# Decoder layer on one core: all normalizations on GpSimd, new keys and values as three fp32r products, the router turned round in 32 columns, gate weights on SyncE's queue, orders refitted

## The edit

- The 48 normalizations of tiles move from VectorE to GpSimd, behind the power that GpSimd already computes.
- ScalarE rounds the second transposes to fp32r (`x2t_hi`) beside the exact copy, VectorE subtracts for the rest (`x2t_lo`), and likewise for the folded matrices (`qk_hi`, `qk_lo`, `vo_hi`, `vo_lo`). The new keys and values become three fp32r products each.
- The router holds its weights, padded to 32 columns, stationary, and streams 128 tokens into one of four groups of 32 PSUM partitions. The logits come out transposed; ScalarE copies them, TensorE transposes them back.
- `gelu_y` shares a buffer with `tnh`, and `x2t_lo` and `x2t_hi` share those of `xn23` and `x3t`, with the waits that this needs.
- The gate weights `w1` (512 KB) and the router weights are loaded on SyncE's queue, `w1` behind w_xy, no longer on ScalarE's.
- The orders of all four engines are fitted anew around this.

```diff
@@ SyncE
             for part in range(2):
                 sp_eng.dma_start(w_xy_raw[:, part], ...)
+            sp_eng.dma_start(w1[:], w_stage1).then_inc(s_w1, 16)
             sp_eng.dma_start(w_att[:]..., w_att_d[0]).then_inc(s_watt, 16)
             load_context(0)
             sp_eng.dma_start(h_raw[:, 0]..., w_att_d[1]).then_inc(s_wfold, 16)
             sp_eng.dma_start(x_all[:, START[1]:, :], ...).then_inc(s_xrest, 16)
+            sp_eng.dma_start(w_r[:]..., w_router).then_inc(s_wr, 16)
+            load_expert(0)
             load_context(1)
-            load_expert(0)
@@ GpSimd
+            def normalize(n, b):
+                if n == 0 and b > 0:
+                    pool.wait_ge(t_done[0].sem, t_done[0].at(b - 1, C))
+                elif n == 1 and b > 0:
+                    pool.wait_ge(t_done[2].sem, t_done[2].at(b - 1, C))
+                elif n == 2:
+                    pool.wait_ge(t_done[1].sem, t_done[1].at(b, C))
+                pool.wait_ge(ln_rstd[n].sem, ln_rstd[n].at(b, 1))
+                for t in range(TILES[b]):
+                    pool.tensor_scalar(xn[n][:, t, :], x_all[:, START[b] + t, :], mv[:, n, t, 0:1], rstd[:, n, t:t + 1],
+                                      ALU.subtract, ALU.mult).then_inc(ln_done[n].sem, 1)
             inverse_deviation(0, 0)
-            earlier_experts()
+            normalize(0, 0)
+            inverse_deviation(0, 1)
...
@@ ScalarE
-            act.dma_start(w1[:], w_stage1).then_inc(s_w1, 16)
-            act.dma_start(w_r[:]..., w_router).then_inc(s_wr, 16)
+            def round_t2(b, c):
+                w = WIDTH[b]
+                if b > 0:
+                    act.wait_ge(split3.sem, split3.all(b - 1))
+                    act.wait_ge(router_done.sem, router_done.all(b - 1))
+                act.wait_ge(t_done[1].sem, t_done[1].at(b, c + 1))
+                act.activation(x2t_hi[:, c, 0:w], pS[c][:, 0:w], ACT.Copy).then_inc(t2_hi.sem, 1)
+            def take_logits(b):
+                rows = LOGIT * TILES[b]
+                act.wait_ge(router_done.sem, router_done.at(b, 1))
+                act.activation(logits[0:rows, :], pS[0][0:rows, 0:P], ACT.Copy).then_inc(logits_taken.sem, 1)
...
@@ TensorE
             def k_new(b, n):
-                pe.wait_ge(t_taken[1].sem, t_taken[1].at(b, C))
-                product(pS[n][:, 0:WIDTH[b]], lambda k: qk[:, k, chunk(n)],
-                        lambda k: x2t[:, k, 0:WIDTH[b]], knew_done.sem)
+                pe.wait_ge(t_taken[1].sem, t_taken[1].at(b, n + 1))
+                pe.wait_ge(t2_lo.sem, t2_lo.at(b, C))
+                split_product(pS[n][:, 0:w], lambda k: qk_hi[:, k, chunk(n)], lambda k: qk_lo[:, k, chunk(n)],
+                              lambda k: x2t_hi[:, k, 0:w], lambda k: x2t_lo[:, k, 0:w], knew_done.sem)
             def v_new(b, n):
                 for t in range(2 * n, 2 * n + 2):
-                    product(pS[1][:, D * (t % 2):D * (t % 2) + D], lambda k: x2t[:, k, chunk(t)],
-                            lambda k: vo[:, k, :], vnew_done.sem if t % 2 else None)
+                    split_product(pS[1][:, D * (t % 2):D * (t % 2) + D], lambda k: x2t_hi[:, k, chunk(t)],
+                                  lambda k: x2t_lo[:, k, chunk(t)], lambda k: vo_hi[:, k, :], lambda k: vo_lo[:, k, :],
+                                  vnew_done.sem if t % 2 else None)
             def router(b):
-                for t in range(TILES[b]):
-                    product(pS[0][:, E * t:E * t + E], lambda k: x3t[:, k, chunk(t)], lambda k: w_r[:, k, :],
-                            router_done.sem if t == TILES[b] - 1 else None)
+                for k in range(C):
+                    for t in range(TILES[b]):
+                        last = pe.matmul(pS[0][LOGIT * t:LOGIT * t + LOGIT, 0:P], w_r[:, k, :], x3t[:, k, chunk(t)],
+                                         start=(k == 0), stop=(k == C - 1))
+                last.then_inc(router_done.sem, 1)
+
+            def logits_transpose(b):
+                rows = LOGIT * TILES[b]
+                pe.wait_ge(logits_taken.sem, logits_taken.at(b, 1))
+                pe.transpose(pS[0][:, P:P + rows], logits[0:rows, :], ident[0:rows, 0:rows]).then_inc(logits_done.sem, 1)
...
@@ VectorE
-            def normalize(n, b):
...
+            def rest_of_t2(b, c):
+                dve.wait_ge(t_done[1].sem, t_done[1].at(b, C))
+                dve.wait_ge(t2_hi.sem, t2_hi.at(b, c + 1))
+                dve.wait_ge(t_taken[1].sem, t_taken[1].at(b, c + 1))
+                dve.tensor_tensor(x2t_lo[:, c, 0:w], pS[c][:, 0:w], x2t_hi[:, c, 0:w].bitcast(F32), ALU.subtract)\
+                    .then_inc(t2_lo.sem, 1)
++            softplus_argument()
             ln_statistics(0, 0)
-            softplus_argument()
-            normalize(0, 0)
             decay_argument()
...
```

More of the change, by code:

```diff
@@ L144, in decoder_kernel @@
         w_q, w_ot = w_att[:, 0], w_att[:, 1]
-        qk = sb("qk", [P, C, D])
-        vo = sb("vo", [P, C, D])
-        w_r = sb("w_r", [P, C, E])
+        qk_hi, vo_hi, qk_lo, vo_lo = (sb(n, [P, C, D], F32R) for n in ("qk_hi", "vo_hi", "qk_lo", "vo_lo"))
+        w_r = sb("w_r", [P, C, LOGIT])
+        logits = sb("logits", [P, P])
         vec = sb("vec", [P, C, 8])
@@ L229, in decoder_kernel @@
         t1_lo = tally("t1_lo", C)
+        t2_hi = tally("t2_hi", C)
+        t2_lo = tally("t2_lo", C)
+        s_fold_lo = sem("fold_lo_taken")
         xr_done = tally("xr_done", C)
@@ L444, in _ @@
             inverse_deviation(2, 1)
-            for c in range(2):
-                round_x3(1, c)
+            normalize(2, 1)
+            round_x3(1, 0)
             rest_of_h(3, 0)
+            round_x3(1, 1)
             for c in range(2):
@@ L505, in _ @@
             for c in range(2):
+                expert_lo(8, c)
+            expert_lo(8, 2)
+            for c in range(2):
                 rest_of_h(17, c)
             for c in range(2):
[L508 to L511, removed]
+                rest_of_h(18, c)
             for c in range(2):
@@ L516, in _ @@
                 rest_of_h(21, c)
-            rest_of_h(22, 0)
+            for c in range(2):
+                rest_of_h(22, c)
+            for c in range(2):
+                rest_of_h(23, c)
             for c in range(2):
                 expert_lo(9, c)
-            rest_of_h(22, 1)
-            for c in range(2):
-                rest_of_h(23, c)
             expert_lo(9, 2)
@@ L528, in _ @@
                 rest_of_h(26, c)
-            expert_lo(10, 0)
             for c in range(2):
                 rest_of_h(27, c)
-            expert_lo(10, 1)
+            for c in range(2):
+                expert_lo(10, c)
             expert_lo(10, 2)
@@ L536, in _ @@
                 rest_of_h(29, c)
-            for c in range(2):
-                rest_of_h(30, c)
+            rest_of_h(30, 0)
+            expert_lo(11, 0)
+            rest_of_h(30, 1)
             for c in range(2):
                 rest_of_h(31, c)
-            for c in range(2):
-                expert_lo(11, c)
+            expert_lo(11, 1)
             expert_lo(11, 2)
@@ L775, in _ @@
                 square(1, c)
+            root(1, 0)
             for c in range(2):
-                root(1, c)
-            gelu(1, 0)
+                take_vctx(1, c)
+            take_kctx(2, 0)
             for c in range(2):
                 take_t3(0, c)
+            root(1, 1)
+            gelu(1, 0)
+            take_kctx(2, 1)
             for c in range(2):
-                take_kctx(2, c)
-            take_kctx(3, 0)
+                take_kctx(3, c)
+            take_kctx(4, 0)
+            take_logits(0)
+            take_kctx(4, 1)
+            gelu(1, 1)
             route_tanh(0)
[L785 to L788, removed]
             route_exponentials(0)
@@ L818, in _ @@
             expert_hi(3)
-            square(2, 1)
-            root(2, 0)
+            for c in range(2):
+                root(2, c)
             for c in range(2):
                 take_vctx(2, c)
-            root(2, 1)
             for c in range(2):
@@ L839, in _ @@
             take_xr(3, 0)
[L840 to L843, removed]
+            take_knew(2, 0)
+            silu(4, 1)
+            round_h(4, 0)
+            take_knew(2, 1)
             take_xr(3, 1)
+            round_h(4, 1)
+            expert_hi(4)
+            exponentials(2)
+            take_vnew(2, 0)
             for c in range(2):
                 sigmoid(3, 0, c)
-            exponentials(2)
-            take_vnew(2, 0)
             silu(5, 0)
@@ L858, in _ @@
                 tanh_of(3, c)
-            square(3, 0)
+            for c in range(2):
+                square(3, c)
             for c in range(2):
                 take_vctx(3, c)
-            square(3, 1)
             for c in range(2):
@@ L905, in _ @@
                 root(4, c)
[L906 to L909, removed]
+            for c in range(2):
+                gelu(4, c)
+            for c in range(2):
```

(187 more changed lines are left out.)

311 lines of the change are left out of this document (171 added, 140 removed).

## What the kernel has to compute

```python
x = x + recurrent(_layernorm(x), ...)   # x@W_xy.T; causal conv of 4; block-diagonal sigmoid gates; linear scan; gelu(y)*h @ W_resid.T
x = x + attention(_layernorm(x), ctx)   # q = x@wq.T; keys and values: 64 of the context and 64 new ones
x = x + experts(_layernorm(x))          # 8 experts, silu(x@Wg)*(x@Wu)@Wd, weighted by the router

def _layernorm(x, axis=-1, eps=1e-05):
    m = jnp.mean(x, axis=axis, keepdims=True)
    v = jnp.var(x, axis=axis, keepdims=True)
    return (x - m) / jnp.sqrt(v + eps)

# attention
q, k_new, v_new = x @ wq.T, x @ wk.T, x @ wv.T
attn = softmax(q @ concat(k_cache, k_new).T / 16)
out = (attn @ concat(v_cache, v_new)) @ wo.T

# router
inh = sigmoid(x @ Wr / temperature)     # 8 logits for each token, then golden-zone weights with a top-2 fallback
```

## Where the time went without the edit

| | |
|---|---|
| median of 3 runs | 438.77 us |
| time of the profiled execution | 438.39 us |
| its span | 436.7 us |
| TensorE matmuls busy | 419.3 us (96%) |
| VectorE busy | 256.8 us (59%) |
| ScalarE busy | 238.5 us (55%) |
| GpSimd busy | 176.9 us (41%) |
| granted TensorE clock | 1.0 in every slice |

### One profiled run, no edit

How to read it: one execution, slowest core, us unless ns; L and a number is a source line. 1 busy time by engine, 2 the same in 40 slices (tenths; PEclk the granted TensorE clock), 3 DMA queues, 4 the chain that set the end, 5 groups by cost and what they waited for, 6 DMA issues and landing times.

```text
span 436.7 us, 6915 instructions
## 1 busy us (share of the span) xinstructions
PE 419.3 (96%) x2544; PEld 356.7 (82%) x2544; DVE 256.8 (59%) x648; ACT 238.5 (55%) x375; POOL 176.9 (41%) x161
## 2 busy tenths in 40 slices
PE   2999999999999989999999999999999999999996
PEld 1876579678868779788898899898898998989886
DVE  4687788849696578957659547343333332443333
ACT  3787993697567984769465534432422423323421
POOL 1231533254505316241652752642452354354552
PEclk9999999999999999999999999999999999999999
DMA  7714031022003000010020100020020010020602
GB/s 260 270 50 121 0 103 44 2 72 74 2 1 110 12 24 2 2 36 38 1 74 2 72 2 0 2 72 2 0 74 0 2 74 0 2 73 2 193 2 72
DMA packets 9649, 21.16 MB, mean 48 GB/s; under 512 B 1040, under 2 KB 5904, under 8 KB 9616
## 3 DMA queue, kind: packets, MB, share of 16 engines
q1 hardware_dynamic: 9040, 20.19, 13.6%
q10 hardware_dynamic: 576, 0.54, 0.4%
HBM read 18.63 MB, written 2.10 MB: 47 GB/s over the span
## 4 chain that ended last, share of the span: by engine, by line
PE 61%; ACT 2%; DVE 1%; issue 1%; POOLq 0%; DVEq 0%
PE bank L1049 54%; PE bank L1041 5%; PE bank L1062 1%; PE bank L1183 1%; PE bank L1201 1%; PE bank L1100 0%; ACT vs L654 0%; POOLq L114 0%; ACT L601 0%; ACT L615 0%; DVE sig L1568 0%; ACT tnh L620 0%; ACT mult L629 0%; DVE sig L1575 0%; ACT L634 0%
## 5 line engine op out<-in xcount | busy, mean ns | idle before, releaser
L1049 PE MATMUL bank<-x3t_parts,w_hi 128*128 128x512 f32 (+1 forms) x640 | 167.6, 351 | 0.6 <-ACT keys L645 0.6
L401 POOL TENSOR_TENSOR h_lo<-h_raw,h_hi 128x512 fp32r<-128x512 f32 x64 | 82.2, 1295 | 165.7 <-ACT h_hi L713 156.3
L1049 PEld LDWEIGHTS bank<-x3t_parts,w_hi 128*128 128x128 f32 x640 | 110.3, 189 | 16.5 <-issue 2.7
L1049 PE MATMUL bank<-x3t_parts,w_lo 128*128 128x512 f32 (+1 forms) x320 | 111.1, 347 | 0.0
L1685 DVE TENSOR_TENSOR h_raw<-bank,h_raw 128x512 f32<-128x512 f32 x64 | 43.7, 689 | 95.7 <-ACT h_raw L709 78.1
L709 ACT ACTIVATE h_raw<-bank 128x512 f32<-128x512 f32 x64 | 37.7, 598 | 94.7 <-PE bank L1049 94.6
L1049 PE MATMUL bank<-w_hi,h_hi 128*128 128x256 f32 x256 | 73.9, 289 | 0.1
L1696 DVE SCALAR_TENSOR_TENSOR x_all<-bank,combine,x_all 128x256 f32<-128x256 f32 x128 | 55.4, 478 | 31.5 <-PE bank L1049 31.3
L1049 PE MATMUL bank<-w_lo,h_hi 128*128 128x256 f32 x256 | 71.5, 279 | 0.0
L1049 PE MATMUL bank<-w_hi,h_lo 128*128 128x256 f32 x256 | 71.5, 279 | 0.0
L1049 PEld LDWEIGHTS bank<-x3t_parts,w_lo 128*128 128x128 f32 x320 | 60.5, 189 | 7.7
(11 more groups left out here) (130 smaller groups left out, 581.2 us busy)
## 6 DMA issues: line engine op xcount, KB each, us to landing
w_raw<-w_experts SPq DMA_DIRECT2D x14, 768.0 KB, 4.3
out<-x_all SPq DMA_DIRECT2D x8, 256.0 KB, 5.3
x_all<-x SPq DMA_DIRECT2D x1, 1792.0 KB, 12.1
ctx_in<-ctx_t SPq DMA_DIRECT2D x3, 512.0 KB, 5.4
h_raw<-ctx_t SPq DMA_DIRECT2D x2, 512.0 KB, 8.7
ctx_in<-ctx_t SPq DMA_DIRECT2D x3, 256.0 KB, 3.1
w_raw<-w_xy SPq DMA_DIRECT2D x2, 256.0 KB, 5.5
w<-w_stage ACTq DMA_DIRECT2D x1, 512.0 KB, 5.6
```

Of the source, the lines that this page charges most:

```text
L401: pool.tensor_tensor(hidden(h_lo, n, f), hidden(h_raw, n, f), hidden(h_hi, n, f).bitcast(F32), ALU.subtract).then_inc(hlo_done.sem, 1)
L1049: last = pe.matmul(dst, p(k), q(k), start=(n == 0), stop=(n == 3 * C - 1))
```

## Expected

TensorE was taken to bound the kernel nearly everywhere; savings of 9 us (products), 3 us (router) and 1 us (gate weights), less 4 us for new waits, gave 438.8 - 13 + 4 = 429.8 us, range 425 to 436.

## Measured

New time over old: 1.0465, so slower.

The changed kernel takes 460.33 us (median of 4 runs, 459.16 to 461.72) where the kernel before takes 438.78 us: the ratio is 1.0465, with a 95% interval of 1.0429 to 1.0501. It is 21.6 us slower, where 9 us less were forecast.

What follows compares the result with a forecast made beforehand.

Steps and rivals of the forecast that it cites:

- The step that failed: Normalizations on GpSimd: 48 move there from VectorE, each priced at about half of GpSimd's 1.3 us for 512 columns.
- all new waits at 4 us: Whole kernel: 4 us taken back for new waits, against 13 us of savings.
- The strongest way to the slower side: ScalarE, 40-60 and 130-160 us: its added 8 us with later GpSimd normalizations become 16 us of TensorE waits; 442 us.
- The sum of saved work: TensorE, new keys and values: fp32 products of 30.1 us become fp32r ones of 21.1 us, 9 us less.
- the term of 3 us: TensorE, router: 7.6 us become at most 4.0, five transposes add 0.8, so 3 us less.
- One more us: Kernel's crowded head: 512 KB of gate weights leave it, where TensorE waits 6.9 and 1.6 us; counted as 1 us.

## Review

### Why the prediction was wrong

**The main cause.** Moving the normalizations to GpSimd tripled their length, and this length stands between the statistics and the transposes of every block. A normalization of a 128x256 tile took 1.35 us on GpSimd (median 1.23) and 0.48 us on VectorE (median 0.41), so a norm of four tiles takes 4.8 to 6.4 us, and TensorE waited 22.7 us for normalized tiles instead of 6.9. With a plain copy of the same tile (0.40 us) in its place, in the same lists and with the same waits, the kernel took 439.5 instead of 460.3 us; with the normalizations back on VectorE and all else of the change kept, 442.2 us. The forecast, 429.8 us, was 30.5 us too low: 20.8 of these go with the length of the operation, and 9.7 remain with the copies.

**The step that failed.** The prediction priced the operation at "about half of its 1.3 us for 512 columns", so 0.65 us, from GpSimd's subtraction of two tensors. That is another operation: per column, the normalization with its two per-partition scalars takes about twice as long as the subtraction. The prediction then put all new waits at 4 us, but TensorE's idle time grew by 18.6 us, 15.8 of them in waits for normalized tiles. GpSimd was busy only 52% of the span, but 24.4 of 30 us between 100 and 130 us. The trace shows both ways in which the length reaches TensorE: at 80 us the transposes of a norm came one by one at GpSimd's 1.2 us per tile, with 0.8 to 0.9 us of waiting between tiles, and a norm whose statistics were ready at 112.5 us began only at 113.7 us, when an expert's weights ahead of it were through. How much each way costs was not tried apart.

The Trainium skill says in "GPSIMD Engine Reference", section "Engine selection", that on GpSimd elementwise work with one input is "roughly line-rate". The copy's 0.40 us agrees, as VectorE took 0.41 us for its normalization of the tile; the operation with one scalar (0.93 us) and with two (1.23 us) does not, and the measurement decides.

**The strongest way to the slower side was the right side with the wrong engine.** For a slower kernel the prediction gave a chance of 0.06. It named 8 us of added work on ScalarE, together with late normalizations from GpSimd, as 16 us of waits and 442 us. ScalarE was not the limit: its busy time rose by 5.6 us over the whole span (238.5 to 244.1), and fell between 40 and 60 us from 19.4 to 18.3 us. With the ten roundings on ScalarE and the rests on VectorE taken out again, the kernel took 461.6 us, no less than with them. Of the two halves of that sentence only the normalizations held, and they cost far more.

**The sum of saved work was too large.** Nine us were expected from three fp32r products for one fp32. In the trace the new values of two tiles went from 1.65 to 1.52 us, start to start: twelve fp32r matmuls every 0.13 us replace eight fp32 records every 0.21 us. The error was to set busy times of whole groups (30.1 us), in which the end of each run of matmuls overlaps the start of the next group, against a spacing for back-to-back matmuls, and to take that spacing as 0.11 us. It came from 303 matmuls in 50.0 us, taken to be of both widths in about equal number; they were 133 of 512 columns and 170 of 256, which gives 0.115 us. With the normalizations on VectorE, the kernel took 446.0 us with plain products and 442.2 us with fp32r ones, and TensorE was busy 421.7 and 417.6 us: the term is about 4 us, not 9. In the changed kernel it was within the scatter (461.6 against 460.3 us); TensorE's waits for normalized tiles were 2.4 us shorter there with the plain products (20.3 against 22.7 us). The router's records fell from 7.6 to 3.2 us, 4.4 less; the five transposes add 1.4 (0.9 and 0.5 us), so the term of 3 us was right. Start to start the 64 records went from 6.8 to about 3.0 us, which agrees. One more us was counted for taking the gate weights out of the crowded first 20 us. Nearly nothing of it shows: with the copies, where GpSimd's length is out of play, TensorE waited 7.3 us for the first tile and 1.0 for a rest of the first norm, before 6.9 and 1.6, so 0.2 us less in all; later it waited 0.7 us for a load of the context, before none.

**Where the rest went.** Even with the copies the kernel was no faster than before. TensorE's busy time fell by 3.5 us (419.3 to 415.8) where 12 were forecast, and its idle time rose by 4.3 us (17.4 to 21.7), with waits for the scan's output (2.7 us, before 1.2), for the context's values (1.4, before none) and for the logits (0.9, before none). So the other parts of the change bought work with new waits. With both the normalizations on VectorE and the plain products, the kernel took 446.0 us, 1.3% more than the kernel before (0.7 to 2.0%). So the new orders (those of the normalizations on VectorE among them), shared buffers, loads and the router together made it slower, and the fp32r products gave back about 4 us of that. How this divides between the fitted orders, the shared buffers and the router's round trip was not tried, and why TensorE's busy time fell by only 3.5 us, less than the 4 and 3 us of the products and the router, stays open.

**The clock.** While TensorE took up the transposes tile by tile at GpSimd's pace, it was busy 1.3 us of 4 (80 to 84 us), and then the granted clock was 0.50 from 84 to 86 us and 0.70 to 88 us, so it ran at 1.2 instead of 2.4 GHz for some 3 us; the same came back from 122 us. With the copies the mean clock was 1.00. The mean over the run, 0.993 of 458 us, puts what the clock withheld at about 3.2 us (an estimate). With the copies, whose matmuls are the same ones, TensorE was busy 415.8 us, 6.2 less than the changed kernel's 422.0. Of these, 4.5 are in the 96 transposes (18.2 against 13.7 us), some of which ran at the lower clock and many of which started anew after a wait; the two effects overlap there and were not taken apart. The Trainium skill ("TensorE: Matmul & The Clock Gate", "The HAM clock gate") ties this clock to how busy the engine has recently been, and this trace agrees.

### What to carry to other kernels

Before work is moved to another engine, price that very operation there, with its kind of operands; half of another operation's time was off by a factor of two here. An engine that is busy half of the time can still set the end, if what moves to it stands between a producer and TensorE: compare the length of the piece in the chain, and not only the load. And take the gain of a cheaper matmul form from start to start of the next product, not from busy times of groups. Where a change has several parts, one run with the heavy part taken out shows whether the others are a gain at all; here they were not.

### What the runs showed of the hardware that was not expected

GpSimd's time for a 128x256 fp32 tile depends strongly on the form: a copy 0.40 us, a subtraction of a per-partition scalar 0.93 us, a subtraction and a multiplication with two scalars 1.23 us (medians), and single ones of the last form up to 2.2 us. A subtraction of two tensors takes 0.73 us for the same width (mean of four, written as fp32r). So in these runs a subtraction on GpSimd that reads one tensor and a per-partition scalar is slower than one that reads two tensors. VectorE does the two-scalar form in 0.41 us.

VectorE's addition of epsilon, four numbers per partition, took 0.17 us at the median. In the changed kernel it once began at 185.21 us while GpSimd was in subtractions of two tensors, took 1.30 us and ended within 0.02 us of the end of that work. In the kernel before it took 1.28 us at 169.28 us and ended within 0.03 us of the end of GpSimd's. So a short operation of VectorE can be as long as what GpSimd has under way; what holds it was not tried.

The time did not grow in proportion to that length: from 0.40 to 0.93 us the kernel lost 6.3 us, from 0.93 to 1.23 us another 14.5 us. TensorE's waits for normalized tiles rose by 5.5 us (7.3 to 12.8) and then by 9.9 (to 22.7), and GpSimd's busy time from 195.7 over 224.2 to 240.5 us. That the first part of the length was hidden behind other work of TensorE would fit this, and was not tried.
